# Masked copies of the queries on GpSimd instead of ScalarE in the first attention

## The chip, the core and the metric

One core of a Trainium2 chip runs the kernel. A core has TensorE (matrix products, with results in the banks of PSUM), VectorE and ScalarE (work on elements), GpSimd (work on elements in SBUF) and SyncE, which here only starts loads and stores. Each engine works through its own queue in order and waits for others through counters (semaphores). In the profile TensorE is PE, VectorE is DVE, GpSimd is POOL and ScalarE is ACT. The metric is the device time of one execution in microseconds.

## The reference

Two layers, each an attention and a feed-forward net, work on 8 batches of 128 tokens with 256 features. The change lies in the first attention, which in short is:

```
x = rmsnorm(layernorm(x)) * w            # 8 x 128 x 256
q, k, v = x @ wq.T, ctx @ wk.T, ctx @ wv.T    # 16 heads of 16 features
attn = softmax(q k^T * 16**-0.5, masked keys = -inf)
out = sigmoid(x @ wg.T) * ((attn v) @ wo.T)
x = x_in + out
```

Its feed-forward net has ternary weights, which are worked out from the given weights (magnitudes, signs, means over groups of 64) while the attention runs. The second layer has an attention without softmax and a net with 4-bit weights; neither is touched.

## The kernel before, in words

Products that need full precision are split: a number is the sum of a high part (rounded) and a low part (the rest), and three products of the parts are added up. Queries and keys lie transposed, features on the 128 partitions, tokens along a row, as `qh`, `ql`, `kh`, `kl`.

Sixteen features of a head are fewer than the 32 rows that TensorE takes as one strip. Two heads therefore share a strip, and the other operand is masked: a tile such as `km` (keys) or `qhm`, `qlm` (queries, high and low part) holds every block of 128 tokens twice, once with the even and once with the odd heads set to zero. Making such a tile of one batch is called a masked copy here. `km`, `qhm` and `qlm` have two buffers, for batches of even and odd number.

The attention goes over the 8 batches twice:

- Maxima. For each batch TensorE computes scores with the queries as stationary operand and `km` as moving one (`scores`, L1086), and VectorE takes row maxima (L739). The gate's products and the first tile means of the ternary weights stand between.
- Exponentials. For each batch TensorE computes transposed scores with `qhm` and `qlm` as moving operands (`scores_transposed`, L1109, whose first product is L1121 and whose others are L1126), ScalarE takes exponentials in two halves (`exponentials`, L513), TensorE forms the weighted values of both halves (L1151) and transposes the result of the batch before back (L1164), and VectorE divides by the sums (`attention_rows`, L750, lines 755, 758 and 761).

In the second pass TensorE's queue for batch b reads: two filling products that nobody reads (L1003), the transposed scores of batch b + 1, the weighted values of the first half of b, the back transpose of b - 1, the weighted values of the second half, a product for tile means (L1136), which waits for the division of b - 1.

ScalarE's queue for batch b reads: exponential of the first half, copy of the weighted values of b - 1 (L483), copy of tile means (L511), exponential of the second half, in some batches magnitudes of ternary weights (L498), then the masked copy of the high parts of batch b + 1 in two activations (`masked_high_queries`, L485), in some batches signs (L503). The masked copies of batches 0 and 1 are made earlier, between the gates.

GpSimd makes the masked copies of the keys in the first pass and those of the low parts of the queries: batches 0 and 1 after the keys of batch 1, the others in the second pass, that of batch b as soon as the transposed scores of batch b - 2 have freed the buffer (`masked_low_queries`, L338).

VectorE's queue in the second pass holds the divisions and, between them, the six steps for each of four parts of the ternary weights (`ternary_weights`, lines 768 to 786) in an order written out in `WEIGHT_STEPS` (L40).

Of the kernel before, what the change touches and what calls it, by code (L numbers as in the profile page):

```python
# [7 lines left out]
ALU = mybir.AluOpType  # L8
ACT = mybir.ActivationFunctionType
AX_X = mybir.AxisListType.X  # L10
F32 = mybir.dt.float32
# [7 lines left out]
B = 8  # L19
D = 256  # L20
KT = D // P
# [3 lines left out]
BPC = CH // P  # L25
# [33 lines left out]
def build(nc, t):  # L59
    ctx = ExitStack()  # L60
    with ctx:
        def sem(name):
            return ctx.enter_context(nc.semaphore(name))

        def sb(name, shape, dt=F32, scope=ctx):
            return scope.enter_context(nc.sbuf_tensor(name, shape, dt))
# [31 lines left out]
        par = cst[:, C_PAR:C_PAR + 2]  # L98
# [32 lines left out]
        qh = sb("qh", [P, KT, TOK], F32R, s1)  # L131
        ql = sb("ql", [P, KT, TOK], F32R, s1)
        qhm = sb("qhm", [P, 2, KT, 2, P], F32R, s1)
# [49 lines left out]
        q_full, q_hi, q_lo = sem("q_full"), sem("q_hi"), sem("q_lo")  # L183
        g_full, g_done = sem("g_full"), sem("g_done")
        km_ready, qhm_ready, qlm_ready, sel_ready = sem("km_ready"), sem("qhm_ready"), sem("qlm_ready"), sem("sel_ready")
        s_full, max_done = sem("s_full"), sem("max_done")
        mt_full, mrow_done, a_step, t_step = sem("mt_full"), sem("mrow_done"), sem("a_step"), sem("t_step")
        st_full, exp_done = sem("st_full"), sem("exp_done")
# [42 lines left out]
        def toks(b):  # L231
            return slice(b * P, (b + 1) * P)

        def pair_bank(turn):

            return 2 * (turn % 3)
# [4 lines left out]
        def strip(s):  # L241
            return slice(s * STRIP, (s + 1) * STRIP)
# [8 lines left out]
        def by_parity(ap):  # L251
            return ap[:, :, None, :].broadcast_to([P, KT, 2, P])

        parities = par[:, None, :, None].broadcast_to([P, KT, 2, P])
# [37 lines left out]
        def _(pool):  # L292
# [37 lines left out]
            def masked_keys(b):  # L330

                pool.wait_ge(k_hi, KT * (b // BPC + 1))
                if b >= 2:
                    pool.wait_ge(s_full, b - 1)
                pool.tensor_tensor(km[:, b % 2, :, :, :], by_parity(kh[:, :, toks(b)].bitcast(F32)), parities,
                                   ALU.mult).then_inc(km_ready, 1)

            def masked_low_queries(b):  # L338

                pool.wait_ge(q_lo, KT * (b // BPC + 1))  # L340
                if b >= 2:
                    pool.wait_ge(st_full, b - 1)
                pool.tensor_tensor(qlm[:, b % 2, :, :, :], by_parity(ql[:, :, toks(b)].bitcast(F32)), parities,
                                   ALU.mult).then_inc(qlm_ready, 1)

            for b in range(B):
                masked_keys(b)
                if b == 1:
                    masked_low_queries(0)
                    masked_low_queries(1)  # L350
            pool.wait_ge(w1_hi, 1)
            pool.tensor_tensor(w1l[:, :], w1[:, :], w1h[:, :].bitcast(F32), ALU.subtract).then_inc(w1_lo, 1)
            for b in range(2, B):
                masked_low_queries(b)

            rstd(2, [0])
# [53 lines left out]
        def _(act):  # L410
# [62 lines left out]
            def gate_rows(r):  # L473
                act.wait_ge(g_full, r + 1)
                act.activation(gate[:, 2 * r:2 * r + 2, :].rearrange("p b d -> p (b d)"), bank[6 + r % 2],
                               ACT.Sigmoid).then_inc(g_done, 1)

            def copy_values(b):

                act.wait_ge(av_full, 2 * b + 2)  # L480
                if b >= 1:
                    act.wait_ge(rows_full, b)
                act.activation(avt[:, :], bank[7], ACT.Copy).then_inc(av_copied, 1)  # L483

            def masked_high_queries(b):  # L485

                if b >= 2:
                    act.wait_ge(st_full, b - 1)
                for e in range(2):
                    act.activation(qhm[:, b % 2, :, e, :], qh[:, :, toks(b)].bitcast(F32), ACT.Copy,  # L490
                                   scale=par[:, e:e + 1]).then_inc(qhm_ready, 1)

            def magnitudes(g):
                act.wait_ge(in_tern, 16 * (g + 1))
                if g >= 3:
                    act.wait_ge(t_done, g - 2)

                act.activation(tab[:, g % 3, :], traw[:, :], ACT.Abs).then_inc(t_abs, 1)  # L498

            def signs(g):  # L500
                if g >= 2:
                    act.wait_ge(t_done, g - 1)
                act.activation(tsg[:, g % 2, :], traw[:, :], ACT.Sign).then_inc(t_sign, 1)  # L503

            def copy_means(k):

                act.wait_ge(t_mean, k + 1)
                g = k // 3
                if g >= 3:
                    act.wait_ge(t_done, g - 2)  # L510
                act.activation(tmn[:, g % 3, k % 3 * CH:(k % 3 + 1) * CH], means_bank(k), ACT.Copy).then_inc(t_copied, 1)  # L511

            def exponentials(u):  # L513
                p = pair_bank(UNITS + u)
                act.wait_ge(st_full, u // 2 + 1)
                if u >= 2:
                    act.wait_ge(av_full, u - 1)
                act.activation(pt[:, u % 2, :, :].rearrange("p h q -> p (h q)"),  # L518
                               ps[:, p:p + 2, :].rearrange("p a n -> p (a n)"), ACT.Exp,
                               bias=maskb[:, u // 2:u // 2 + 1], scale=SCALE).then_inc(exp_done, 1)  # L520

            gate_rows(0)
            masked_high_queries(0)
            gate_rows(1)
            magnitudes(0)
            gate_rows(2)
            signs(0)
            gate_rows(3)
            masked_high_queries(1)
            copy_means(0)  # L530
            magnitudes(1)
            copy_means(1)
# [4 lines left out]
            for b in range(B):  # L537
                exponentials(2 * b)
                if b == 0:
                    copy_means(5)  # L540
                else:
                    copy_values(b - 1)
                if b - 1 in MEANS_IN_EXPS:
                    copy_means(MEANS_IN_EXPS[b - 1])
                exponentials(2 * b + 1)
                if b in (0, 3):
                    magnitudes(2 if b == 0 else 3)
                if 1 <= b and b + 1 < B:
                    masked_high_queries(b + 1)
                if b in (2, 4):  # L550
                    signs(2 if b == 2 else 3)
            xt_high(1, [0])
# [439 lines left out]
        def _(pe):  # L992
# [116 lines left out]
            def scores_transposed(b):  # L1109

                if b == 0:
                    pe.wait_ge(max_done, UNITS - 1)
                else:
                    pe.wait_ge(max_done, UNITS)
                    pe.wait_ge(exp_done, 2 * b - 1)
                pe.wait_ge(mrow_done, b // BPC + 1)
                pe.wait_ge(qhm_ready, 2 * (b + 1))
                pe.wait_ge(qlm_ready, b + 1)
                out = [bank[pair_bank(UNITS + 2 * b + s // 2) + s % 2] for s in range(NS)]
                for s in range(NS):  # L1120
                    pe.matmul(out[s], sel[strip(s), b, :], mrow[strip(s), b // BPC, :, :], start=True, stop=False)  # L1121
                for hd in range(KT):
                    at = slice(hd * 2 * P, (hd + 1) * 2 * P)
                    for keys, queries in ((kh, qhm), (kl, qhm), (kh, qlm)):
                        for s in range(NS):
                            mm = pe.matmul(out[s][:, at], keys[strip(s), hd, toks(b)], queries[strip(s), b % 2, hd, :, :],  # L1126
                                           start=False, stop=(hd == KT - 1 and queries is qlm))
                mm.then_inc(st_full, 1)
# [39 lines left out]
            for b in range(B):  # L1168
# [13 lines left out]
                if b >= 4:  # L1182
                    pe.wait_ge(max_done, 2 * b)
                    fill(FILL_MAX, 2 * b + 2)
            pe.wait_ge(sel_ready, 1)
            scores_transposed(0)
            group_means(5)
            pe.wait_ge(t_copied, 5)
# [271 lines left out]
```

## Time and profile before

| | |
|---|---|
| runs, median (lowest to highest) | 392.72 us (389.58 to 394.72), 3 runs |
| profiled execution, own time | 389.26 us |
| its span | 387.4 us |
| busy: TensorE, VectorE, ScalarE, GpSimd | 86%, 71%, 40%, 27% of the span |
| mean granted clock of TensorE | 0.945 |
| load of one part of the ternary weights, issue to landing | 4.3 us |

The span runs from the first to the last instruction of the profiled execution; its own time has what lies around that. Shares of busy time are means over stages with different limits. The first pass of the attention lies at about 33 to 53 us of the span, the second at 53 to 114 us.

### The profile page before, as it was taken

What the parts mean: (1) busy time and instruction counts of PE and PEld (TensorE: products, weight loads), DVE (VectorE), ACT (ScalarE), POOL (GpSimd) and SP (SyncE); (2) the same over time, 40 slices, a digit from 0 to 9 for tenths busy, and PEclk for the clock granted to TensorE, in tenths of its full rate; (3) what the DMA queues carried; (4) which work ended last, traced back from release to release, by engine and by line L of the source; (5) the groups of instructions that cost most, each with busy time, mean ns of one, the idle gap of its engine ahead of it and who ended that gap; (6) DMA issues with size and microseconds to landing.
All of it is one profiled execution on the core that took longest, in us unless ns stands there. A gap on an engine that the chain in (4) does not pass through costs nothing.

```text
span 387.4 us, 5949 instructions
## 1 busy us (share of the span) xinstructions
PE 334.4 (86%) x2248; PEld 273.4 (71%) x2256; DVE 273.5 (71%) x486; ACT 154.4 (40%) x224; POOL 104.6 (27%) x77
## 2 busy tenths in 40 slices
PE   7868977665789799998993876999999999999995
PEld 5766745443566578887783465888888888888884
DVE  2697994643267878887969599759577775957774
ACT  4564686757442655553352213432131212213120
POOL 1084432111000244455364141130321303032130
PEclk9999996768769999999999789999999999999999
DMA  7800220200000400000001100020220202020003
GB/s 239 330 3 0 83 81 3 83 0 2 2 2 4 158 4 0 0 0 2 1 0 33 50 0 3 0 81 5 77 61 22 83 0 81 8 73 0 0 0 108
DMA packets 7101, 16.29 MB, mean 42 GB/s; under 512 B 808, under 2 KB 3240, under 8 KB 7080
## 3 DMA queue, kind: packets, MB, share of 16 engines
q1 hardware_dynamic: 5304, 14.56, 12.1%
q10 hardware_dynamic: 1776, 1.44, 1.2%
q8 instruction: 14, 0.23, 0.3%
q14 instruction: 7, 0.06, 0.1%
HBM read 14.95 MB, written 1.05 MB: 41 GB/s over the span
## 4 chain that ended last, share of the span: by engine, by line
PE 61%; DVE 18%; issue 9%; ACT 9%; POOL 2%; another core or an unknown queue 0%; DVEq 0%; ACTq 0%; POOLq 0%
PE ps L1241 11%; PE ps L1242 11%; PE ps L1245 8%; PE ps L1257 6%; PE ps L1258 6%; PE ps L1260 4%; PE ps L1151 2%; ACT pt L518 2%; DVE stats L672 2%; DVE mx L739 2%; PE ps L995 2%; PE ps L1126 2%; PE ps L1164 2%; DVE xtl L695 1%; PE ps L997 1%
## 5 line engine op out<-in xcount | busy, mean ns | idle before, releaser
L852 DVE TENSOR_TENSOR mid<-ps,gact 128x512 f32<-128x512 f32 x48 | 33.1, 690 | 42.3 <-PE ps L1245 34.6
L388 POOL TENSOR_TENSOR sll<-wf,slh 128x1536 fp32r<-128x1536 f32 x9 | 31.8, 3529 | 104.2 <-ACT slh L412 104.2
L632 ACT ACTIVATE gact<-ps 128x512 f32<-128x512 f32 x32 | 19.2, 600 | 90.8 <-PE ps L1245 90.8
L1241 PE MATMUL ps<-xth,slh 128*128 128x512 f32 x128 | 50.7, 396 | 0.0
L1242 PE MATMUL ps<-xtl,slh 128*128 128x512 f32 x128 | 50.6, 395 | 0.0
L1245 PE MATMUL ps<-xth,sll 128*128 128x512 f32 x128 | 50.5, 395 | 0.0
L1257 PE MATMUL ps<-slh,hidh 128*128 128x256 f32 x128 | 36.2, 282 | 0.1
L1258 PE MATMUL ps<-slh,hidl 128*128 128x256 f32 x128 | 36.0, 281 | 0.0
L1260 PE MATMUL ps<-sll,hidh 128*128 128x256 f32 x128 | 36.0, 281 | 0.0
L858 DVE TENSOR_TENSOR hidl<-mid,hidh 128x512 fp32r<-128x512 f32 x48 | 34.2, 712 | 1.7
L313 POOL TENSOR_TENSOR rs<-va,mhalf 128x4 f32<-128x4 f32 x10 | 10.3, 1026 | 86.4 <-DVE va L678 86.4
L856 DVE CAST hidh<-mid 128x512 fp32r<-128x512 f32 x48 | 31.4, 653 | 1.6
L370 POOL TENSOR_TENSOR acc<-acc,sq 128x512 f32<-128x512 f32 x17 | 22.1, 1305 | 27.9 <-ACT sq L573 27.9
L1245 PEld LDWEIGHTS ps<-xth,sll 128*128 128x128 f32 x128 | 24.1, 188 | 5.7
L1241 PEld LDWEIGHTS ps<-xth,slh 128*128 128x128 f32 x128 | 24.2, 189 | 4.4
L1242 PEld LDWEIGHTS ps<-xtl,slh 128*128 128x128 f32 x128 | 24.1, 189 | 4.3
L1241 PE MATMUL ps<-xth,slot 128*128 128x512 f32 x64 | 25.6, 399 | 0.9 <-DVE xtl L695 0.9
L1257 PEld LDWEIGHTS ps<-slh,hidh 128*128 128x128 f32 x128 | 24.1, 188 | 1.9 <-DVE hidl L858 0.5
L1242 PE MATMUL ps<-xtl,slot 128*128 128x512 f32 x64 | 25.2, 394 | 0.0
L1258 PEld LDWEIGHTS ps<-slh,hidl 128*128 128x128 f32 x128 | 24.2, 189 | 1.4
L1260 PEld LDWEIGHTS ps<-sll,hidh 128*128 128x128 f32 x128 | 24.2, 189 | 0.0
L518 ACT ACTIVATE pt<-ps,maskb 128x1024 f32<-128x1024 f32 x16 | 17.8, 1113 | 15.5 <-PE ps L1151 15.5
(180 smaller groups left out, 788.8 us busy)
## 6 DMA issues: line engine op xcount, KB each, us to landing
packed<-in_packed SPq DMA_DIRECT2D x9, 384.0 KB
scl<-in_scl SPq DMA_DIRECT2D x9, 384.0 KB
traw<-in_tern SPq DMA_DIRECT2D x4, 768.0 KB, 4.3
ct<-in_ctx SPq DMA_DIRECT2D x2, 512.0 KB, 6.9
x<-in_x ACTq DMA_DIRECT2D x2, 512.0 KB, 12.4
out<-x SPq DMA_DIRECT2D x4, 256.0 KB, 2.3
w<-in_w SPq DMA_DIRECT2D x1, 768.0 KB, 8.6
w<-in_w SPq DMA_DIRECT2D x1, 640.0 KB, 10.1
```

The source lines that it names most:

```text
L370: pool.tensor_tensor(acc[:, 1 - u % 2, :], acc[:, 1 - u % 2, :], sq[:, u % 2, :], ALU.add).then_inc(f["acc_done"], 1)
L388: pool.tensor_tensor(sll[:, slot, :, :], wf[:, :, :], slh[:, slot, :, :].bitcast(F32), ALU.subtract).then_inc(f["slot_ready"], 1)
L518: act.activation(pt[:, u % 2, :, :].rearrange("p h q -> p (h q)"), ps[:, p:p + 2, :].rearrange("p a n -> p (a n)"), ACT.Exp, bias=maskb[:, ...
L852: dve.tensor_tensor(mid[:, u % 2, :], bank[2 * (u % 2) + 1], gact[:, u % 2, :], ALU.mult).then_inc(f["pair_free"], 1)
L856: dve.tensor_copy(hidh[:, u % 2, :], mid[:, u % 2, :]).then_inc(f["hi_done"], 1)
L858: dve.tensor_tensor(hidl[:, u % 2, :], mid[:, u % 2, :], hidh[:, u % 2, :].bitcast(F32), ALU.subtract).then_inc(f["hid_ready"], 1)
L1241: pe.matmul(out, wts[0], xth[:, e, cols(c)], start=(e == 0), stop=False)
L1242: mm = pe.matmul(out, wts[0], xtl[:, e, cols(c)], start=False, stop=last and passes == 2)
L1245: mm = pe.matmul(out, wts[1], xth[:, e, cols(c)], start=False, stop=last)
L1257: pe.matmul(out, hi, wts[0], start=False, stop=False, skip_group_check=True)
L1258: mm = pe.matmul(out, lo, wts[0], start=False, stop=False, skip_group_check=True)
L1260: mm = pe.matmul(out, hi, wts[1], start=False, stop=False, skip_group_check=True)
```

## The change

GpSimd makes the masked copies of the high parts too, in one instruction for a batch, each just ahead of the copy of the low part. Those of batches 0 and 1 come after the keys of batches 3 and 4; the low copies of these batches move there with them. Those of batches 2 to 7 are made in the second pass, as soon as the transposed scores two batches earlier have freed the buffer. ScalarE's 16 activations and their function go. The counter `qhm_ready` goes up by one for a batch instead of two, and TensorE's wait is for that.

```diff
@@ -343,14 +343,23 @@
+            def masked_high_queries(b):
+
+                pool.wait_ge(q_hi, KT * (b // BPC + 1))
+                if b >= 2:
+                    pool.wait_ge(st_full, b - 1)
+                pool.tensor_tensor(qhm[:, b % 2, :, :, :], by_parity(qh[:, :, toks(b)].bitcast(F32)), parities,
+                                   ALU.mult).then_inc(qhm_ready, 1)
+
             for b in range(B):
                 masked_keys(b)
-                if b == 1:
-                    masked_low_queries(0)
-                    masked_low_queries(1)
+                if b in (3, 4):
+                    masked_high_queries(b - 3)
+                    masked_low_queries(b - 3)
             pool.wait_ge(w1_hi, 1)
             pool.tensor_tensor(w1l[:, :], w1[:, :], w1h[:, :].bitcast(F32), ALU.subtract).then_inc(w1_lo, 1)
             for b in range(2, B):
+                masked_high_queries(b)
                 masked_low_queries(b)
@@ -482,14 +491,6 @@
-            def masked_high_queries(b):
-
-                if b >= 2:
-                    act.wait_ge(st_full, b - 1)
-                for e in range(2):
-                    act.activation(qhm[:, b % 2, :, e, :], qh[:, :, toks(b)].bitcast(F32), ACT.Copy,
-                                   scale=par[:, e:e + 1]).then_inc(qhm_ready, 1)
-
@@ -520,13 +521,11 @@
             gate_rows(0)
-            masked_high_queries(0)
             gate_rows(1)
...
             gate_rows(3)
-            masked_high_queries(1)
             copy_means(0)
@@ -545,8 +544,6 @@
                     magnitudes(2 if b == 0 else 3)
-                if 1 <= b and b + 1 < B:
-                    masked_high_queries(b + 1)
                 if b in (2, 4):
                     signs(2 if b == 2 else 3)
@@ -1114,7 +1111,7 @@
-                pe.wait_ge(qhm_ready, 2 * (b + 1))
+                pe.wait_ge(qhm_ready, b + 1)
                 pe.wait_ge(qlm_ready, b + 1)
```

GpSimd's queue before, from the masked keys of batch 0 (`km`) to the low copies of batches 2 to 7 (`qlm`); `w1l` is a low part of weights of the second layer:

```order
L335 TENSOR_TENSOR km<-kh,cst 128x512 [waits k_hi] x2
L343 TENSOR_TENSOR qlm<-ql,cst 128x512 [waits q_lo] x2
L335 TENSOR_TENSOR km<-kh,cst 128x512 [waits s_full,k_hi] x6
L352 TENSOR_TENSOR w1l<-w,w1h 128x1280 [waits w1_hi]
L343 TENSOR_TENSOR qlm<-ql,cst 128x512 [waits st_full,q_lo] x6
```

The same place now, as far as the copies of batch 3:

```order
L335 TENSOR_TENSOR km<-kh,cst 128x512 [waits k_hi] x2
L335 TENSOR_TENSOR km<-kh,cst 128x512 [waits s_full,k_hi] x2
L351 TENSOR_TENSOR qhm<-qh,cst 128x512 [waits q_hi]
L343 TENSOR_TENSOR qlm<-ql,cst 128x512 [waits q_lo]
L335 TENSOR_TENSOR km<-kh,cst 128x512 [waits s_full,k_hi]
L351 TENSOR_TENSOR qhm<-qh,cst 128x512 [waits q_hi]
L343 TENSOR_TENSOR qlm<-ql,cst 128x512 [waits q_lo]
L335 TENSOR_TENSOR km<-kh,cst 128x512 [waits s_full,k_hi] x3
L360 TENSOR_TENSOR w1l<-w,w1h 128x1280 [waits w1_hi]
L351 TENSOR_TENSOR qhm<-qh,cst 128x512 [waits st_full,q_hi]
L343 TENSOR_TENSOR qlm<-ql,cst 128x512 [waits st_full,q_lo]
L351 TENSOR_TENSOR qhm<-qh,cst 128x512 [waits st_full,q_hi]
```

Four copies now stand between the keys of batch 3 and those of batch 5, none between the keys of batches 1 and 2; in the second pass the copies come in pairs.

ScalarE's queue before, in the second pass, from the second exponential of batch 1 to that of batch 2, with signs of the ternary weights at its end (`pt` exponentials, `avt` copy of weighted values, `tmn` tile means):

```order
L518 ACTIVATE pt<-ps,maskb 128x1024 [waits av_full,st_full]
L483 ACTIVATE avt<-ps 128x512 [waits rows_full,av_full]
L511 ACTIVATE tmn<-ps 128x512 [waits t_mean]
L518 ACTIVATE pt<-ps,maskb 128x1024 [waits av_full,st_full]
L490 ACTIVATE qhm<-qh,cst 128x2x128 [waits st_full]
L490 ACTIVATE qhm<-qh,cst 128x2x128
L503 ACTIVATE tsg<-traw 128x1536 [waits t_done]
```

The same place now:

```order
L519 ACTIVATE pt<-ps,maskb 128x1024 [waits av_full,st_full] x2
L492 ACTIVATE avt<-ps 128x512 [waits rows_full,av_full]
L512 ACTIVATE tmn<-ps 128x512 [waits t_mean]
L519 ACTIVATE pt<-ps,maskb 128x1024 [waits av_full,st_full]
L504 ACTIVATE tsg<-traw 128x1536 [waits t_done]
```

The two activations with `qhm` are gone, and nothing else on ScalarE has changed its place.

## Rows read from the trace of the kernel before

**Rows 1.** Waits, 30 to 120 us: who waited for whom, us, times, longest.

```profile
DVE den L755 <- PE ps L1164: 31.5, 7, 5.5
...
PE ps L1121 <- ACT qhm L490: 14.9, 6, 3.6
```

**Rows 2.** Chain that ended last, 77 to 80 us: start, us, what.

```profile
77.02 1.11 ACT pt L518
78.13 1.37 ACT tab L498
79.50 0.80 ACT qhm L490 x2
```

**Rows 3.** Timeline of TensorE, second pass: start, us, engine, line, operation, idle before.

```profile
57.01 0.51 PE L1121 MATMUL ps<-mrow,sel 32*128 32x512 f32 x4 [2.15 <-ACT pt L518]
...
63.84 0.51 PE L1121 MATMUL ps<-mrow,sel 32*128 32x512 f32 x4 [2.37 <-ACT qhm L490]
...
71.33 0.51 PE L1121 MATMUL ps<-mrow,sel 32*128 32x512 f32 x4 [2.22 <-ACT qhm L490]
...
80.54 0.80 PE L1121 MATMUL ps<-mrow,sel 32*128 32x512 f32 x4 [3.59 <-ACT qhm L490]
...
88.87 0.80 PE L1121 MATMUL ps<-mrow,sel 32*128 32x512 f32 x4 [2.32 <-ACT qhm L490]
...
96.82 0.51 PE L1121 MATMUL ps<-mrow,sel 32*128 32x512 f32 x4 [2.22 <-ACT qhm L490]
...
103.28 0.80 PE L1121 MATMUL ps<-mrow,sel 32*128 32x512 f32 x4 [2.22 <-ACT qhm L490]
```

**Rows 4.** Timeline of GpSimd: keys of batch 3, low copy of batch 3.

```profile
36.91 1.04 POOL L335 TENSOR_TENSOR km<-kh,cst 128x512 fp32r<-128x512 f32 x1 [2.04 <-PE ps L1100]
...
58.37 1.56 POOL L343 TENSOR_TENSOR qlm<-ql,cst 128x512 fp32r<-128x512 f32 x1 [2.83 <-PE ps L1126]
```

**Rows 5.** Timeline of TensorE, first pass: scores of batches 4 and 5.

```profile
42.69 0.50 PE L1096 MATMUL ps<-maskr,ones_r 32*128 32x512 f32 x4 [0.61 <-DVE mx L739]
...
45.90 0.51 PE L1096 MATMUL ps<-maskr,ones_r 32*128 32x512 f32 x4
```

**Rows 6.** Timeline of ScalarE: first exponential of batch 4.

```profile
83.76 1.11 ACT L518 ACTIVATE pt<-ps,maskb 128x1024 f32<-128x1024 f32 x1 [3.48 <-PE ps L1151]
```

**Rows 7.** Stretches: length, busy us of each engine, PEclk, DMA share, GB/s.

```profile
80.50:85.50 5.00, 4.96 (x64) 3.66 (x64) 0.71 (x3) 1.11 (x1) 1.04 (x1) 0.50 0.00 0
96.80:101.00 4.20, 3.70 (x66) 2.58 (x67) 0.85 (x3) 2.07 (x3) 0.00 (x0) 1.00 0.00 0
```

**Rows 8.** Timeline of VectorE, second pass: weight steps and divisions.

```profile
59.07 1.68 DVE L782 TENSOR_TENSOR tmn<-tmn,tgt 128x1536 bf16<-128x1536 bf16 x1
...
67.15 0.17 DVE L755 TENSOR_SCALAR den<-ps 128x16 f32<-128x16 f32 x1 [5.42 <-PE ps L1164]
...
70.56 0.96 DVE L779 TENSOR_TENSOR tmn<-tab,tmn 128x1536 bf16<-128x1536 bf16 x1
...
75.96 0.95 DVE L782 TENSOR_TENSOR tmn<-tmn,tgt 128x1536 bf16<-128x1536 bf16 x1
...
84.72 0.17 DVE L755 TENSOR_SCALAR den<-ps 128x16 f32<-128x16 f32 x1 [5.36 <-PE ps L1164]
...
88.52 0.96 DVE L786 TENSOR_TENSOR tern<-tmn,tsg 128x1536 bf16<-128x1536 bf16 x1
```

**Rows 9.** Timelines of VectorE and TensorE, end of the second pass.

```profile
99.22 0.18 DVE L755 TENSOR_SCALAR den<-ps 128x16 f32<-128x16 f32 x1 [5.54 <-PE ps L1164]
...
107.45 0.17 DVE L755 TENSOR_SCALAR den<-ps 128x16 f32<-128x16 f32 x1 [4.64 <-PE ps L1164]
...
112.97 1.39 DVE L695 TENSOR_TENSOR xtl<-ps,xth 128x512 fp32r<-128x512 f32 x2
...
114.50 0.35 PE L995 MATMUL ps<-w0h,xth 128*128 128x256 f32 x1 [0.93 <-DVE xtl L695]
```

## The prediction, made before the changed kernel ran

> **What bounds the kernel now.** I read the waits first, then the chain that ended last, then each engine's timeline in the stretch they point to. The waits of the first attention name one wait of TensorE that the change touches: the transposed scores wait for ScalarE's masked copies of the high parts, 6 times and 14.9 us in all [rows 1]. The same view shows VectorE waiting 31.5 us for the back transposes, so VectorE is not the first limit there. The chain shows why the wait counts: before the transposed scores of batch 4 it runs through ScalarE alone, an exponential, a conversion of the ternary weights (1.37 us) and then the two activations of the masked copy (0.80 us) [rows 2]. The copy stands last in ScalarE's queue behind work that TensorE doesn't need yet, and TensorE is idle meanwhile. The timeline of TensorE gives the sizes: the transposed scores of batches 2 to 7 start after idle times of 2.37, 2.22, 3.59, 2.32, 2.22 and 2.22 us, 14.94 us together [rows 3]. From the start for batch 1 (57.01) to the start for batch 7 (103.28) are 46.27 us, in six intervals of 6.83, 7.49, 9.21, 8.33, 7.95 and 6.46 us. So the change acts on these 46 us; nothing in later stages runs other code.
>
> **The change part by part.**
>
> *Removed from ScalarE:* 16 activations, in pairs of 0.80 us on the chain [rows 2]. The two pairs in the maxima stage are worth nothing: what follows them on ScalarE are gates, conversions and means that wait for TensorE or a load. The six pairs in the exponentials are the whole wait above.
>
> *Added to GpSimd:* 8 copies of the shape that it already makes for the keys in 1.04 us [rows 4], so 8.3 us. Its one masked copy that met a busy VectorE took 1.56 us [rows 4]. These are the two ends for a copy; I take 1.04 for those alone.
>
> *Moved on GpSimd, in the maxima stage:* the low copies of batches 0 and 1 leave their place ahead of the keys of batch 2; with the high copies they now stand behind the keys of batches 3 and 4. Queued behind them are the keys of batches 4 to 7, for which TensorE's scores wait. The keys of batch 3 start at 36.91 as before. Then come two copies and the keys of batch 4: done at 36.91 + 4 x 1.04 = 41.1, and wanted by the scores at 42.69 [rows 5]. Two more copies and the keys of batch 5: 41.1 + 3 x 1.04 = 44.2, wanted at 45.90. Both fit, by 1.6 and 1.7 us; at 1.56 a copy the second would come 0.4 us late (36.91 + 1.04 + 2 x 1.56 + 1.04 + 2 x 1.56 + 1.04 = 46.3). VectorE's maxima cover this, and its cost is 0, at worst 0.4 us.
>
> *The wait:* in the exponentials a pair of copies is now released by the end of the scores two batches earlier. A pair takes 2.1 us, or 3.1 if both are held up; the shortest interval above is 6.46, less its wait 4.24, and a pair has nearly two of them. The wait for the copies goes. What is late next for the same scores is the exponential of the batch before: for batch 5 it ran from 83.76 to 84.87 [rows 6], and without the wait the scores would start at 88.87 - 2.32 = 86.55. It is ready. The intervals less their waits are 4.46, 5.27, 5.62, 6.01, 5.73 and 4.24 us, sum 31.33; the gain up to here is 14.94 us.
>
> *The clock:* the granted clock was 0.50 (1.2 GHz) in the longest of these intervals, after TensorE had stood idle, and 1.00 (2.4 GHz) in the shortest [rows 7]. With less idle time it may stay up. Bounds from both rows: all five intervals after the first at 6.01 us, or at 4.24 us. I keep the mixture of the trace, since VectorE (next) leaves a faster TensorE little.
>
> *VectorE against GpSimd:* this is the term that I can't read off directly. One masked copy and one step of the ternary weights met at 59 us: the step took 1.68 us [rows 8], alone 0.95; the copy took 1.56 instead of 1.04. So a meeting cost VectorE 0.73 us. VectorE's queue from the division of batch 0 to the last weight step ahead of the next division ends at 71.52, 4.37 us after its start; from batch 2 on it takes 4.76 us (84.72 to 89.48) [rows 8]. With one pair of copies meeting it in each, 1.46 us more: 5.83 and 6.22 us. TensorE's next tile means wait for the division, so these are floors of the third and fifth interval: 0.21 and 0.49 us above the 5.62 and 5.73. The fourth, whose weight steps I take as in the shorter of the two, has 6.01 and is not reached. The floor costs 0.70 us. Ends: 0 if copies and steps don't meet, and 11 meetings of 0.73 us if all 12 copies meet a step and VectorE is always last (one has met already): 8.0 us.
> The Trainium skill ("SBUF — State Buffer", section "SBUF: two separate sides") speaks against the change here: a VectorE operation with two inputs in SBUF and a GpSimd operation exclude each other for a whole instruction. By that rule each meeting would cost up to the copy's 1.04 us, and the floors of the third to fifth interval (6.45, 6.45 and 6.84 us) would cost 2.4 us instead of 0.70; the row at 59 us shows such a mutual delay, with 0.73 us.
>
> *Behind the loop:* the division of batch 5 starts at 107.45; four weight steps, the next division and two splits follow on VectorE until the output product starts at 114.50 [rows 9]. This run of 7.05 us moves as a whole, so the gain is carried through.
>
> **Sum.** 14.94 - 0.70 = 14.2 us. The profiled execution took 389.26 us (span 387.4), so 375.0 us by its own time. It lies 3.46 us under the median of the runs shown (392.72); against the median the forecast is 392.7 - 14.2 = 378.5 us.
>
> **Rivals.**
>
> 1. *TensorE's clock stays up and the copies miss the weight steps.* For it: a pair starts when the scores end, and the back transpose and division lie next. Intervals: 4.46, 4.24, then VectorE's bare 4.37, 4.37 and 4.76, then 4.24, sum 26.4; gain 19.8 us. The stretch from the scores of batch 7 to the division of batch 5 shrinks too: 4.17 us (103.28 to 107.45) at the low clock, 2.40 us (96.82 to 99.22 [rows 9]) at the high one, 1.8 us more. 371.1 us. Against it: VectorE's runs of four steps fill a 4.4 us interval wholly, so the copies would have to fall beside the short divisions alone.
>
> 2. *GpSimd and VectorE block each other throughout.* 8.0 us of the 14.9 are given back: 392.7 - 6.9 = 385.8 us, no change by 2%. Against it: batches 4 to 6 carry few weight steps or none before their division, so not every copy can meet one.
> The same page's exclusive hold would be this rival at its full length; 11 x 1.04 = 11.4 us would go back, and 389.2 us remain.
>
> 3. *Slower: the pair itself becomes the period.* Place: GpSimd's queue, where the copies of one batch follow each other and the scores wait for both. An interval can't be shorter than a pair. The gain is gone once a pair takes the mean interval of now, 46.27 / 6 = 7.7 us, or 3.9 us a copy; 2% slower needs (46.27 + 7.9) / 6 = 9.0 us, 4.5 us a copy, and gives 400.6 us. Against it: the slowest copy in the trace took 1.56.
>
> 4. *Another wait takes over unseen* (the exponentials, or the load and conversion of the ternary weights in front of them): the gain halves or vanishes, 385 to 393 us. Against the exponential speak the 1.7 us that it had to spare [rows 6].
>
> **Chances and range.** Forecast 0.62, with a range of its own from 376 to 382: its slow end is the low clock in all five intervals, 4.46 + 4 x 6.01 + 6.22 = 34.7, gain 11.6, so 381.1 us. Rival 1 0.18, rival 2 0.13, rival 3 0.03, rival 4 0.04. The range of 8 in 10 reaches into rivals 1 and 2: 371 to 385 us. Two per cent, about what a measurement of this kernel can tell from no change, is 7.9 us: faster than 384.9 are the forecast, rival 1 and the mild quarter of rival 2, 0.83; within 2% the rest of rival 2 and rival 4, 0.14; slower 0.03.
>
> **What would show it.** Right: no wait of the transposed scores for a masked copy; the six intervals add up to 31 to 33 us; the keys of batches 4 and 5 later on GpSimd, but the maxima back to back as before. The collisions: weight steps of 1.5 us or more on VectorE beside copies on GpSimd, and tile means that wait for the division. The clock: granted 0.5 in fewer microseconds of the stretch. Wrong: the scores waiting for GpSimd or for an exponential, the maxima torn apart by late keys, or a difference that arises outside the stretch.

## The result and the profile after

The changed kernel takes 373.96 us (median of 4 runs, 373.44 to 377.28); the kernel before, run beside it, 392.34 us. The ratio is 0.9552 with an interval of 0.9468 to 0.9636. The forecast was 378.5 us, the range 371 to 385. A few executions are slower than the others of the same kernel (in the table further down one each of the change again, one batch ahead and the same again); the ratios leave them out, the medians and ranges do not.

The page of the profiled execution (own time 373.44 us; busy us, share of the span, instructions):

```profile
span 371.7 us, 5955 instructions
PE 327.4 (88%) x2256; PEld 268.7 (72%) x2256; DVE 277.2 (75%) x486; ACT 147.5 (40%) x208; POOL 115.7 (31%) x85
```

The span is 15.7 us shorter. ScalarE has as large a share as before, so the shares alone don't tell what happened. The transposed scores do, in TensorE's timeline (the first product of a batch, now L1118; start, us, what, idle before), to be held beside [rows 3]:

```profile
60.00 0.80 PE L1118 MATMUL ps<-mrow,sel 32*128 32x512 f32 x4 [2.14 <-ACT pt L519]
65.27 0.80 PE L1118 MATMUL ps<-mrow,sel 32*128 32x512 f32 x4
69.91 0.50 PE L1118 MATMUL ps<-mrow,sel 32*128 32x512 f32 x4
74.94 0.51 PE L1118 MATMUL ps<-mrow,sel 32*128 32x512 f32 x4
79.84 0.51 PE L1118 MATMUL ps<-mrow,sel 32*128 32x512 f32 x4
85.25 0.50 PE L1118 MATMUL ps<-mrow,sel 32*128 32x512 f32 x4
89.42 0.51 PE L1118 MATMUL ps<-mrow,sel 32*128 32x512 f32 x4
98.76 0.35 PE L992 MATMUL ps<-w0h,xth 128*128 128x256 f32 x1 [2.91 <-DVE xtl L692]
```

The last brackets hold idle time; from batch 2 on there is none: the wait of the scores is gone. The six intervals are 5.27, 4.64, 5.03, 4.90, 5.41 and 4.17 us, 29.42 together instead of 46.27. From batch 7 to the output product (last row; its start before is in [rows 9]) are 9.34 us instead of 11.22. So the stretch from the scores of batch 1 to the output product went from 57.49 to 38.76 us: 16.85 + 1.88 = 18.73 us gained.

The profiles differ by less, since the scores of batch 1 start 3.0 us later, at 60.00 instead of 57.01 [rows 3]. That loss lies ahead of every changed instruction: an activation of ScalarE that neither kernel changed starts at 30.01 instead of 27.00, and the first of the moved copies ran at 31.62. The rows of the stretch 18 to 33 us (start and end, length, busy us of PE, PEld, DVE, ACT, POOL, then granted clock, DMA share, GB/s), the changed kernel first and the kernel before below it, show it:

```profile
18.00:33.00 15.00, 11.14 (x62) 10.47 (x61) 12.19 (x35) 7.05 (x13) 8.83 (x8) 0.77 0.02 6
...
18.00:33.00 15.00, 11.21 (x75) 9.68 (x73) 13.08 (x36) 8.26 (x15) 10.23 (x10) 1.00 0.02 5
```

The granted clock is 0.77 instead of 1.00. The first row maximum starts at 37.27 instead of 34.26, and from there to the scores of batch 1 both kernels need 22.7 us. Kernels below with the old code there start it anywhere from 35.14 to 37.34, the latest at a granted clock of 0.77 too, so I take it for chance; no run shows what made the clock fall there. By medians the gain is 18.4 us, about what the stretch gives alone.

What bounds the loop now stands in the chain that ended last (start, us, what; 73 to 78 us):

```profile
73.27 0.10 DVE den L752
...
74.01 0.98 DVE tmn L779
74.99 0.02 issue
75.01 0.96 DVE tern L783
75.97 0.48 DVE tmn L765
76.46 0.02 issue
76.48 1.69 DVE tmn L768
78.17 0.10 DVE den L752
```

Where ScalarE stood alone before [rows 2], VectorE stands alone: a division, weight steps, the next division. It stays so from 68.15 to 84.42 us. TensorE's wait for the division has grown by it, from 1.4 to 5.1 us; it stands at the product for tile means (who waited for whom, us, times, longest; 30 to 120 us):

```profile
PE ps L1133 <- DVE xn L758: 5.1, 5, 1.7
```

One of the steps in the chain takes 1.69 us instead of 0.96; GpSimd's timeline shows the reason:

```profile
67.12 1.04 POOL L351 TENSOR_TENSOR qhm<-qh,cst 128x512 fp32r<-128x512 f32 x1 [1.58 <-PE ps L1123]
68.11 1.04 POOL L343 TENSOR_TENSOR qlm<-ql,cst 128x512 fp32r<-128x512 f32 x1
71.27 1.18 POOL L351 TENSOR_TENSOR qhm<-qh,cst 128x512 fp32r<-128x512 f32 x1 [2.12 <-PE ps L1123]
72.42 1.75 POOL L343 TENSOR_TENSOR qlm<-ql,cst 128x512 fp32r<-128x512 f32 x1
76.31 1.04 POOL L351 TENSOR_TENSOR qhm<-qh,cst 128x512 fp32r<-128x512 f32 x1 [2.15 <-PE ps L1123]
77.31 1.75 POOL L343 TENSOR_TENSOR qlm<-ql,cst 128x512 fp32r<-128x512 f32 x1
```

and VectorE's the other side of the pair at 71 to 73 us:

```profile
71.59 1.68 DVE L776 TENSOR_TENSOR tmn<-tab,tmn 128x1536 bf16<-128x1536 bf16 x1
73.19 0.16 DVE L752 TENSOR_SCALAR den<-ps 128x16 f32<-128x16 f32 x1
...
73.67 0.42 DVE L758 TENSOR_TENSOR xn<-ps,rden 128x256 f32<-128x256 f32 x1
```

The step starts at 71.59 while the high copy runs until 72.45, and ends 0.82 us after that. The low copy starts at 72.42 and ends at 74.17, 0.90 us after the step's end at 73.27. So they take turns. The division, which reads PSUM, then runs beside the same copy at 0.16 and 0.42 us, undisturbed. In the third to fifth interval, which VectorE sets, only one of the two copies therefore costs VectorE anything: steps of 1.68 or 1.69 us stand at 71.59, 76.48 and 81.90, one in each, and the step after the division at 73.19 starts 0.16 us before the copy ends and is not stretched. Earlier both copies of a pair do hold a step:

```profile
62.96 1.68 DVE L779 TENSOR_TENSOR tmn<-tmn,tgt 128x1536 bf16<-128x1536 bf16 x1
64.67 1.68 DVE L783 TENSOR_TENSOR tern<-tmn,tsg 128x1536 bf16<-128x1536 bf16 x1
68.15 0.17 DVE L752 TENSOR_SCALAR den<-ps 128x16 f32<-128x16 f32 x1 [1.80 <-PE ps L1161]
```

There it costs nothing, since VectorE then waits 1.80 us for TensorE.

The clock, by stretch (columns as above; granted clock is the third from the end):

```profile
60.00:66.00 6.00, 6.00 (x71) 4.40 (x75) 5.86 (x5) 5.65 (x7) 3.29 (x2) 0.50 0.10 39
66.00:74.00 8.00, 6.41 (x131) 4.46 (x123) 5.95 (x11) 6.45 (x8) 4.76 (x4) 0.98 0.10 16
74.00:83.00 9.00, 7.44 (x134) 5.07 (x134) 8.76 (x12) 7.84 (x10) 4.70 (x5) 1.00 0.21 78
83.00:91.00 8.00, 6.10 (x114) 4.28 (x114) 3.46 (x9) 6.02 (x8) 1.48 (x1) 1.00 0.01 2
91.00:98.00 7.00, 4.05 (x72) 2.87 (x64) 6.17 (x13) 4.34 (x6) 0.00 (x0) 1.00 0.00 0
```

The low level (1.2 GHz) is left in little more than the first interval, where TensorE is busy for all 6.00 us; there it sets the 5.27 us. Afterwards TensorE has the full clock (2.4 GHz), where the trace of before had 0.69 to 0.79 in each of five stretches from 57 to 97 us. Two of them:

```profile
71.00:80.00 9.00, 5.23 (x66) 3.57 (x67) 4.62 (x8) 6.64 (x9) 1.04 (x1) 0.74 0.28 89
80.00:89.00 9.00, 6.06 (x70) 4.22 (x72) 4.11 (x7) 4.67 (x8) 1.04 (x1) 0.69 0.00 0
```

In the changed kernel VectorE is busy 8.76 of 9 us in 74 to 83 us.

### The profile page after: what moved, and what is told of

It is laid out like the page before. It is cut to its first block, busy times and chain, and to the rows that moved or that the text cites. A ratio compares the mean times of both kernels' runs of the same rounds, so it can differ in the third digit from the quotient of the medians.

```text
span 371.7 us, 5955 instructions
## 1 busy us (share of the span) xinstructions
PE 327.4 (88%) x2256; PEld 268.7 (72%) x2256; DVE 277.2 (75%) x486; ACT 147.5 (40%) x208; POOL 115.7 (31%) x85
## 4 chain that ended last, share of the span: by engine, by line
PE 61%; DVE 23%; issue 9%; ACT 4%; POOL 3%; DVEq 0%; ACTq 0%; POOLq 0%
PE ps L1238 12%; PE ps L1239 12%; PE ps L1242 8%; PE ps L1254 6%; PE ps L1255 6%; PE ps L1257 4%; DVE stats L669 2%; DVE mx L736 2%; PE ps L992 2%; PE ps L1012 2%; PE ps L994 2%; PE ps L993 2%; PE ps L1000 2%; DVE xtl L692 2%; ACT xn L460 1%
## 5 line engine op out<-in xcount | busy, mean ns | idle before, releaser
L1012 PE MATMUL ps<-cst,xn 128*128 128x128 f32 x96 | 13.9, 291 | 11.4 <-DVE xn L941 5.3
```

Of the source, the lines that this page charges most:

```text
L1012: mm = pe.transpose(bank[j][:, q * P:(q + 1) * P], src(c * BPC + q, e), ident)
```

## The experiments

The theory after the result had four parts. The gain comes from the place of the copy in ScalarE's queue. About a third of it is clock that TensorE's waits had cost. Copies on GpSimd cost one meeting in each interval that VectorE sets; a meeting is a copy and a weight step that hold each other up. The moves in the maxima stage are worth nothing. Rivals were that relief of ScalarE as such brings the gain, that the lead of two batches is what matters, and that the copies on GpSimd still cost much. All times below are medians, "stretch" is from the scores of batch 1 to the output product in the profiled run. Each ratio is to the kernel before as it ran beside that kernel, with medians from 392.34 to 395.84 us, and not to the first row.

| kernel | time, us (lowest to highest) | ratio to before | six intervals, us | stretch, us |
|---|---|---|---|---|
| before | 392.34 (389.58 to 394.72) | | 6.83 7.49 9.21 8.33 7.95 6.46 | 57.49 |
| the change | 373.96 (373.44 to 377.28) | 0.9552 [0.9468, 0.9636] | 5.27 4.64 5.03 4.90 5.41 4.17 | 38.76 |
| the change again | 374.85 (371.79 to 377.70) | 0.9454 [0.9365, 0.9542] | 4.37 4.27 5.22 4.89 5.41 4.17 | 37.67 |
| maxima as before | 373.51 (373.23 to 375.68) | 0.9465 [0.9396, 0.9534] | 3.87 4.90 5.01 4.90 5.41 4.17 | 37.61 |
| ScalarE, two ahead | 376.56 (375.15 to 377.01) | 0.9532 [0.9460, 0.9604] | 5.27 4.62 5.00 6.04 5.15 4.17 | 39.60 |
| before, more filling | 384.84 (384.36 to 386.99) | 0.9751 [0.9690, 0.9812] | 6.89 6.45 7.97 7.48 6.45 6.46 | 51.04 |
| no copies | 373.64 (371.16 to 375.18) | 0.9482 [0.9407, 0.9558] | 4.21 4.46 4.27 5.25 4.35 4.16 | 36.04 |
| one batch ahead | 373.68 (370.91 to 379.54) | 0.9422 [0.9330, 0.9515] | 4.79 4.17 5.02 4.90 5.40 4.16 | 37.78 |
| steps spread | 372.17 (370.90 to 373.21) | 0.9420 [0.9361, 0.9479] | 4.21 4.48 4.17 5.40 5.68 4.16 | 37.45 |
| steps spread, tail | 368.13 (367.96 to 369.26) | 0.9321 [0.9268, 0.9374] | 4.28 4.42 4.17 5.30 4.36 4.17 | 34.23 |
| the same again | 369.79 (368.11 to 374.16) | 0.9447 [0.9356, 0.9539] | 4.35 4.38 4.17 5.19 4.36 4.17 | 34.14 |
| and part 3 loaded early | 368.29 (366.93 to 369.41) | 0.9360 [0.9287, 0.9433] | 3.87 4.16 4.90 4.17 4.16 4.17 | 32.96 |

Times of one row scatter by 1 to 9 us, whatever is changed, so the intervals of the traces decide below wherever less than some 3 us is in dispute.

**The change again**, unaltered, for the scatter:

> The changed kernel once more, as the base for the others of this set: 374 us within 1.5 us. In its first profile TensorE's granted clock fell to 0.5 from 22 to 28 us, in a part that the change doesn't touch; if that is chance, other profiles of it and of its variants lack it and are 2 to 3 us shorter there.

The first two intervals came out at 4.37 and 4.27 us instead of 5.27 and 4.64; the third to sixth repeated within 0.2 us. The granted clock of 60 to 66 us was 0.72 here and 0.50 in the first profile. So the first interval is set by a clock that falls differently from run to run, the third to fifth by VectorE's weight steps. In 22 to 28 us the clock was 0.72 instead of 0.50, so it had fallen there too, though less, and the first row maximum came 1.2 us earlier (36.06) and not 2 to 3. Only the kernel before and the one with more filling had 1.00 there; but ScalarE two ahead, whose code up to the second pass is that of before, had 0.50. So this loss doesn't come from the change.

**The maxima stage as before.** From the change, ScalarE makes the copies of batches 0 and 1 again:

```diff
-                if b in (3, 4):
-                    masked_high_queries(b - 3)
-                    masked_low_queries(b - 3)
+                if b == 1:
+                    masked_low_queries(0)
+                    masked_low_queries(1)
...
             gate_rows(0)
+            masked_high_queries(0)
             gate_rows(1)
...
             gate_rows(3)
+            masked_high_queries(1)
```

> The changed kernel with its part in the maxima undone: the high copies of batches 0 and 1 on ScalarE between the gates again, the low copies of these batches ahead of the keys of batch 2. My theory is that this part is worth nothing, since VectorE's maxima cover it: 374.0 us as with the whole change, within 1.5 us. The rival, that the later keys on GpSimd cost something or the freed ScalarE gains something there, would show as a difference above 2 us and as another length of the stretch from the first maximum to the first transposed scores.

373.51 us, and the stretch is that of the change again (37.61 and 37.67). From the first row maximum to the scores of batch 1 are 22.73 us, in every kernel of the table between 22.73 and 22.76. This part of the change is worth nothing.

**The copies on ScalarE, one batch earlier.** From the kernel before, nothing is moved to GpSimd:

```diff
-                if 1 <= b and b + 1 < B:
-                    masked_high_queries(b + 1)
+                if b + 2 < B:
+                    masked_high_queries(b + 2)
```

> The kernel before with one change: ScalarE makes the high copy of batch b + 2 in the place where it made that of batch b + 1. The copy stays on ScalarE, but TensorE needs it one batch later. If the gain of the change comes from where the copy stood in ScalarE's queue (theory), the wait of the transposed scores goes here too: 374 us, 372 to 377, with ScalarE's 5.2 us of work in the batches with a conversion of ternary weights as the longest interval. If the gain comes from taking 0.8 us a batch off ScalarE (rival), the wait shrinks only in part and the time stays above 383 us.

376.56 us, 17.8 us less than the kernel before beside it (394.38) and 3 us more than the variants of the change in the same set (373.51 and 373.68): nearly the whole gain with ScalarE's work unchanged. The waits of the transposed scores for the copy are gone; two others of 0.96 and 0.92 us remain. ScalarE's timeline shows where the first comes from (idle before, in brackets):

```profile
77.62 1.48 ACT L498 ACTIVATE tab<-traw 128x1536 bf16<-128x1536 f32 x1 [1.27 <-DMA traw<-in_tern]
79.01 0.90 ACT L490 ACTIVATE qhm<-qh,cst 128x256 fp32r<-128x256 f32 x2
79.81 1.09 ACT L518 ACTIVATE pt<-ps,maskb 128x1024 f32<-128x1024 f32 x1
```

The copy, now needed by nobody yet, still stands ahead of an exponential that is needed at once, behind magnitudes that waited for a load. The fourth interval grew to 6.04 us by it. So the wait was one of order in a queue. On GpSimd, where the copy stands in front of no exponential, the stretch is 0.8 to 1.9 us shorter.

**The kernel before with more filling products**, so that TensorE never stands idle long in its waits, while the masked copies stay where they were:

```diff
-FILL_MAX, FILL_EXP = 4, 2
+FILL_MAX, FILL_EXP = 4, 10
```

> The kernel before with ten filling products instead of two ahead of each of the transposed scores of batches 2 to 7. The wait for ScalarE's copy stays; TensorE is busy during most of it, and its clock may stay at 1.0. It tells apart how much of the gain is the clock. Theory: the clock alone gives 1 to 1.5 us an interval and about 1.5 us behind the loop, 383 to 386 us, and the wait itself is the rest. Rival 1: the clock is most of the gain, 376 to 379 us. Rival 2: the clock is worth nothing, since ScalarE's chain sets the interval: 391 to 394 us.

The waits, and two stretches (columns as above):

```profile
PE ps L1121 <- ACT qhm L490: 4.7, 6, 1.9
```

```profile
66.00:74.00 8.00, 7.17 (x111) 5.16 (x111) 4.53 (x9) 6.34 (x8) 2.08 (x2) 1.00 0.10 15
74.00:83.00 9.00, 6.68 (x79) 4.81 (x75) 4.21 (x9) 5.83 (x8) 1.04 (x1) 0.85 0.19 78
```

The scores still wait 6 times for the copy, after the filling, and yet the kernel is 2.5% faster (ratio 0.969 to 0.981, so whether it is more than 2% stays open). With 0.85 to 1.00 granted instead of 0.69 to 0.79, the stretch falls from 57.49 to 51.04 us. By these traces, and with the wait still there, 6.45 of the change's 18.73 us are clock that came back; the other 12.28 us are the wait proper, less the meetings. The times give the clock more: 11.0 us against the kernel before beside it (395.84), where the change again gives 21.0. Since the runs of that kernel before scatter by 4.5 us, a third is the share of one pair of traces and not a firm figure.

**No copies of batches 2 to 7.** From the change, these copies are left out, so their scores are computed from the copies of batches 0 and 1:

```diff
-            for b in range(2, B):
-                masked_high_queries(b)
-                masked_low_queries(b)
...
-                pe.wait_ge(qhm_ready, b + 1)
-                pe.wait_ge(qlm_ready, b + 1)
+                pe.wait_ge(qhm_ready, min(b, 1) + 1)
+                pe.wait_ge(qlm_ready, min(b, 1) + 1)
```

> The changed kernel without GpSimd's masked copies of batches 2 to 7, high and low: TensorE multiplies with the copies of batches 0 and 1 instead, so the attention of the later batches is left uncomputed in truth. It shows what the copies cost beside VectorE's weight steps. Theory: VectorE's queue sets the intervals of batches 3 to 5 and one copy in each holds a step by 0.73 us; without copies they shrink from 5.03, 4.90 and 5.41 to about 4.4, 4.3 and 4.8 us and the time falls by 2 to 2.5 us, to 371.5 to 372. Rival: TensorE sets the intervals and the meetings cost nothing: 374.0 us.

The third and fifth interval fell to 4.27 and 4.35 us (from 5.03 and 5.41): 0.76 and 1.06 us. The weight steps with two inputs are all back at 0.95 or 0.96 us. The fourth rose to 5.25 us instead of falling, and ScalarE's timeline says why:

```profile
74.62 1.48 ACT L496 ACTIVATE tab<-traw 128x1536 bf16<-128x1536 f32 x1 [1.33 <-DMA traw<-in_tern]
```

The magnitudes of part 3 wait for the load of the raw weights, which waits for the signs of part 2, and the next exponential stands behind them. A faster loop ran into the load's 4.3 us. The time, 373.64 us, is the rival's and not the theory's: the gain is less than the scatter. The intervals and steps show the meetings all the same. So all twelve copies cost 1.6 to 2.7 us of the stretch, as long as the load stands in the way.

**One batch ahead instead of two.** From the change:

```diff
-                    pool.wait_ge(st_full, b - 1)
+                    pool.wait_ge(st_full, b)
```

> The changed kernel, but GpSimd's pair of copies of a batch is released by the transposed scores of the batch just before instead of two batches before. Theory: a pair takes 2.1 to 3.3 us and an interval of 4.2 to 5.4 us less the scores' 1.1 us leaves 3.0 us or more, so most of it stays hidden behind the weighted values and the back transpose; 374 to 377 us. Rival: the lead of two batches is what the gain rests on; the scores then wait for GpSimd by 1 to 2 us in each of six intervals, 380 to 385 us.

373.68 us, and a stretch of 37.78 us: as the change. Once the scores waited for GpSimd, 0.44 us. The lead of two batches is not what brings the gain; an idle GpSimd makes the pair in time either way.

**The weight steps spread**, at most three between two divisions, since VectorE's runs of four steps plus a meeting set the intervals:

```diff
-WEIGHT_STEPS = {0: [(0, k) for k in range(4)], 1: [(0, 4), (0, 5), (1, 0), (1, 1)], 2: [(1, k) for k in range(2, 6)],
-                3: [(2, k) for k in range(4)], 4: [(2, 4), (2, 5)], 6: [(3, k) for k in range(4)], 7: [(3, 4), (3, 5)]}
+WEIGHT_STEPS = {0: [(0, k) for k in range(4)], 1: [(0, 4), (0, 5), (1, 0)], 2: [(1, 1), (1, 2)],
+                3: [(1, 3), (1, 4), (1, 5)], 4: [(2, 0), (2, 1), (2, 2)], 5: [(2, 3), (2, 4), (2, 5)], 6: [(3, k) for k in range(4)], 7: [(3, 4), (3, 5)]}
```

> The changed kernel with VectorE's weight steps of the first three parts spread more evenly over the batches: 3 or fewer between two divisions up to batch 4 and 3 in batch 5, where there were none. Theory: VectorE's queue with one meeting set the intervals of batches 3 to 5 (5.03, 4.90, 5.41 us); spread, they fall towards TensorE's 4.2 us, and the time by 1.5 to 2.5 us, to 371.5 to 372.5. Rival: something else, such as ScalarE's 4.6 us of work, holds these intervals: 374 us.

The third interval fell to 4.17 us, the fourth stood at 5.40 behind the same load (1.38 us), and the fifth rose to 5.68 at a granted clock of 0.76 in 79 to 83 us; in the 5 us before it was 0.85, and TensorE was busy for 3.37 of them. The time of 372.17 us lies where the theory had it, but by luck: the stretch hardly moved (37.45 instead of 37.67).

**The same, with four of part 3's steps behind the two splits** at the end of the loop, so that the output product doesn't wait for them:

```diff
-                ... 6: [(3, k) for k in range(4)], 7: [(3, 4), (3, 5)]}
+                ... 6: [(3, 0), (3, 1)]}
...
             xt_low(1, [0])
+            for k in range(2, 6):
+                ternary_weights(3, k)
```

> As the kernel with the steps spread, and the last four steps of the fourth part behind the splits for the output product instead of ahead of the division of batch 6. In the changed kernel TensorE waits 2.9 us there for VectorE's splits. Theory: the output product starts about 2 us earlier, less some tenths for the division of batch 7, which now comes behind the four steps; 1 to 2 us below the spread steps alone, 370 to 371 us. Rival: the four steps hold the division of batch 7 as long as they held that of batch 6: no difference.

> The version with the weight steps spread and four of them behind the splits, once more beside the next kernel. Expected 368 us within 1.5 us. Intervals of the transposed scores from batch 1 on 4.2 to 4.5 us except the fourth at 5.3 us, where ScalarE's magnitudes of part 3 wait about 1.3 us for the load.

368.13 and 369.79 us, a larger gain than the 370 to 371 us expected first. The way from the scores of batch 7 to the output product is 7.53 us instead of 9.34, 1.8 us as in the theory. Another 1.3 us of the stretch (34.23 instead of 37.45) come from the fifth interval, 4.36 us instead of 5.68, where the clock stayed up this time (1.00 in 74 to 83 us). Again the fourth interval alone stands out (5.30 and 5.19 us).

**The load of part 3 early.** Raw weights of part 3 go into the space of the transposed tokens' low parts, which nobody reads in the second pass, so this load no longer waits for the signs of part 2:

```diff
+        spare = sb("spare", [P, TG], F32, sx)
+        sx.close()
         xtl = sb("xtl", [P, KT, TOK], F32R)
...
-            for i in range(NG):
+            for i in range(NG - 1):
+                if i == 2:
+                    sp.wait_ge(g_full, B // 2)
+                    sp.dma_start(raw(3), t["tern"][:, 3 * TG:4 * TG]).then_inc(in_tern3, 16)
```

> The same with the raw weights of part 3 loaded into the space of the transposed tokens, which are not read during the second pass, so that this load no longer waits for ScalarE's signs of part 2. If the load alone stretches the fourth interval: no wait of the magnitudes for a load, the fourth interval falls from 5.3 to 4.2 to 4.6 us, the stretch from the scores of batch 1 to the output product from 34.2 to 33.2 to 33.5 us, time 0.7 to 1.1 us below the kernel beside it. If something else on ScalarE or VectorE holds it (magnitudes, signs and two exponentials in one interval are 4.6 us of work on ScalarE), the interval stays above 5.0 us and the time moves by less than 0.3 us. If the earlier load disturbs the first pass, the maxima take longer instead.

The magnitudes of part 3 in ScalarE's timeline, with no wait before them:

```profile
73.11 1.49 ACT L508 ACTIVATE tab<-spare 128x1536 bf16<-128x1536 f32 x1
```

The fourth interval is 4.17 us: the load was the whole reason. Five of six intervals are now 3.87 to 4.17 us. The third became 4.90, where copies meet two steps of VectorE (0.55 and 0.96 us elsewhere):

```profile
66.18 1.38 DVE L774 TENSOR_SCALAR tmn<-tmn 128x1536 bf16<-128x1536 bf16 x1
...
68.58 1.73 DVE L782 TENSOR_TENSOR tgt<-tmn,tab 128x1536 bf16<-128x1536 bf16 x1
```

The stretch is 32.96 us, 1.2 less than beside it. The median of 368.29 us is 1.5 below the kernel beside it, but the runs overlap, so the time doesn't settle this last step; its profiled run, its slowest, lost 2.6 us behind the loop (span less the output product's start, 275.6 us instead of 273.0) at a granted clock of 0.97 and 0.90, in 92 to 165 and 165 to 175 us, where the other run had 1.00. Both versions beat the kernel before and the changed one (373.96 and 374.85).

## Why the prediction was right, and which steps missed

The main cause was the forecast one. The size was not: 373.96 us lies in the range, but below the 376 to 382 us given to the forecast itself, and the six intervals add up to 29.42 us where 31 to 33 were named as the sign. Part of rival 1 came true.

- **The wait.** Right: 14.94 us of waits for the copy went, and behind the first interval the scores got no other. What grew in their place is the wait that the prediction had as its floor, that of the tile means for VectorE's division: 5.1 us instead of 1.4. Rivals 3 and 4 didn't come. The exponential was ready, as worked out from [rows 6]. In the second pass ScalarE waits 0.60 us for the load here, which stretched no interval; where it waited 1.27 us or more (ScalarE two ahead, no copies, steps spread), the fourth interval grew.
- **The maxima stage.** Right at 0. The keys of batches 4 and 5 came later, the maxima stayed covered.
- **The clock: the first step that missed.** "I keep the mixture of the trace, since VectorE (next) leaves a faster TensorE little." The mixture was itself made by the waits that the change removed. The second interval came out at 4.64 us instead of 5.27, the sixth at 4.17 instead of 4.24, and the tail 1.88 us shorter: 2.58 us. The fourth came out at 4.90 instead of 6.01, but only 0.18 of this is the clock: at the high level the floor of two meetings, 5.83 us, would have held it. The first interval went the other way, 5.27 instead of 4.46 at the low clock, 0.81 us (4.37 in the second profile). Net 1.95 us. The prediction had named the bound of 4.24 us from [rows 7] itself.
- **The tail: a part of the same step.** "This run of 7.05 us moves as a whole": it did (91.83 to 98.76 is 6.93 us), but I had not asked about the way from the scores of batch 7 to that division. It shrank from 4.17 to 2.41 us, as rival 1 had it.
- **The meetings: the second step that missed, in number.** The price of 0.73 us held (1.68 or 1.69 less 0.96). I counted two for each pair; there was one in each of the intervals that VectorE sets, since the second copy's rest falls beside the division, which reads PSUM and isn't held. The third to fifth interval came out at 5.03, 4.90 and 5.41 us instead of 5.83, 5.83 and 6.22: 2.54 us. Together 1.95 + 2.54 = 4.49 us, the whole distance from the forecast's 14.24 us to 18.73 us.
- **Rival 2 and the exclusive hold.** The Trainium skill ("SBUF — State Buffer", section "SBUF: two separate sides") says that whichever of the two operations starts first holds the shared ports for its whole length and the other waits. The rows agree to within some 0.15 us: after the high copy's end at 72.45 the step needs 0.82 us of its 0.96, after the step's end the low copy 0.90 us of its 1.04. But the delay is at most the rest of the other operation, not its length: the step began with 0.86 us of the copy left and lost 0.72. So the 1.04 us that I made of the rule was its upper end. The same section of the Trainium skill also names a VectorE operation in a mode that uses both port pairs. The step with one tensor input in the last profile above (1.38 us, 0.55 to 0.57 elsewhere) was held too, by a copy that ran from 66.10 to 67.14.
- **The rest of rival 1** held in part: the clock rose, but the copies did not miss the steps. Its 371.1 us lies 2.9 us below what came, the forecast 4.5 us above.

## What to carry to other kernels

A wait of the fastest engine for a small operation is first a question of where that operation stands in its queue: moving it one place of the loop earlier on the same engine gave nearly what another engine gave. Sum such a wait with the clock that it costs: where TensorE's granted clock is mixed in a stretch full of waits, ask which of them made it fall, and price the intervals without them at the high level, bounded by the next engine. Then look at once at that next engine's runs between two of TensorE's waits, for they are the new period, and at the loads that a faster loop reaches sooner.

## What the runs showed of the hardware that was not expected

- What a copy on GpSimd costs VectorE depends on what it meets: in the changed kernel a weight step that began during a copy lost 0.72 us and the copy after it 0.71 us; a division beside a copy, with PSUM as a source, lost nothing.
- Eight more products that nobody reads, in waits that stayed, made the kernel before 2.5% faster. Nothing else was changed, and the granted clock of the stretch rose from between 0.69 and 0.79 to between 0.85 and 1.00.
- The same code at 18 to 33 us ran at a granted clock of 0.77 in one profile and 1.00 in another, and over all profiles the first row maximum started up to 3.1 us apart behind it. A difference of that size between two profiles has to be located before it is given a reason.
